# A four-stage transformer kernel: order of the first loads, place and size of the modulation products, and who sends the first maxima

## The diff under test

1. SP's first list: `w_ada[0]` is loaded in two pieces, sections 0 and 1 first, sections 2 to 5 behind the attention weights; `ld_const` counts three constants; `lowmask` and `wgate` have a semaphore of their own, `ld_route`. ACT starts the load of x's other batches only after its two weight copies. The projection copy is started by POOL behind its load of `w_ada[1]`.
2. PE makes only the first half of layer 0's modulation ahead; the second half and both gates come behind q and k tiles 0 to 3. DVE and ACT follow.
3. Halves of layers 1 and 2 are cut into twelve parts per layer (`MOD_PARTS`), one part at each of twelve successive places; each part is copied by DVE, and the sixth of a half is followed by the three DVE steps. Layer 1's start at place 0, layer 2's at place 21. The gates, and with them the loads behind them, and the skew products move later.
4. In all three layers `put_ones` comes ahead of the stacks on SP, and the first maxima are sent by ACT.

```diff
-SKEW_AT = [(0, 3, 0, "C"), (0, 3, 1, "A"), (0, 3, 1, "C"), (0, 3, 2, "A"), (1, 0, 1, "A"), (1, 0, 2, "A")]
+SKEW_AT = [(0, 3, 2, "A"), (0, 3, 2, "C"), (0, 3, 3, "A"), (0, 3, 3, "C"), (1, 0, 2, "C"), (1, 0, 3, "A")]
-MOD_AT = {(0, 0, "C"): [("M", (1, 0))], (0, 1, "C"): [("M", (1, 1))], (0, 2, "C"): [("G", (1, 0))], (0, 3, "A"): [("G", (1, 1))],
-          (1, 2, "C"): [("M", (2, 0))], (1, 3, "C"): [("M", (2, 1))], (2, 0, "C"): [("G", (2, 0))], (2, 1, "A"): [("G", (2, 1))]}
+MOD_PARTS = [(half, s, c) for half in range(2) for s in range(2) for c in range(KC)]
+MOD_AT = {}
+for l_, first_ in ((1, 0), (2, 21)):
+    work_ = [("M", (l_,) + part_) for part_ in MOD_PARTS] + [("G", (l_, 0)), ("G", (l_, 1))]
+    for i_, w_ in enumerate(work_):
+        at_ = first_ + i_ - (i_ >= 12)
+        MOD_AT.setdefault(divmod(at_ // 3, TT) + ("ABC"[at_ % 3],), []).append(w_)
...
# SP
-            load_ada(sp, 0)
+            load_ada(sp, 0, "ld_ada0", slice(0, 2 * C))
...
             load_attention_weights(0)
+            load_ada(sp, 0, "ld_adar", slice(2 * C, MOD))
             for dst, src in ((lowmask[:, :, :], a["lowmask"][:, 0]), (wgate[:, :, :], a["w_gate"].rearrange("c p e -> p c e"))):
-                sp.dma_start(dst, src).then_inc(S["ld_const"], 16)
+                sp.dma_start(dst, src).then_inc(S["ld_route"], 16)
...
+                sp.wait_ge(S["oT_ones"], l + 1)
+                put_ones(0)
+                put_ones(1)
                 stack(B * l, 0)
                 stack(B * l, 1)
                 stack(B * l, 2)
-                sp.wait_ge(S["oT_ones"], l + 1)
-                put_ones(0)
-                maxima(G0, 0)
-                put_ones(1)
# POOL
             pool.wait_ge(S["gate_mm"], 2)
-            load_ada(pool, 1)
+            load_ada(pool, 1, "ld_ada1")
+            pool.dma_start(wpd..., a["wproj"]...).then_inc(S["ld_dense"], 16)
# PE, in start()
                     for tile in range(QT - 1):
                         qk_tile(it, tile)
+                    if l == 0:
+                        pe.wait_ge(S["ld_adar"], 32)
+                        modulation_half(1, bank_free("M", (0, 1), "md_step", 6))
+                        for u in range(2):
+                            modulation_gate(0, u, bank_free("G", (0, u), "gate_cp", u + 1))
...
-            modulation(0)
-            pe.wait_ge(S["ld_const"], 16 * 6)
+            pe.wait_ge(S["ld_ada0"], 32)
+            modulation_half(0, 2)
+            pe.wait_ge(S["ld_const"], 16 * 3)
# ACT
-            act.dma_start(xres[:, TT:B * TT, :], a["x"][1:B]...).then_inc(S["ld_x"], 16)
-            act.dma_start(wpd..., a["wproj"]...).then_inc(S["ld_dense"], 16)
...
             qkv_weights_high(0)
-            gate_out(0, 0, 3)
-            gate_out(0, 1, 4)
+            act.dma_start(xres[:, TT:B * TT, :], a["x"][1:B]...).then_inc(S["ld_x"], 16)
...
+                    if l == 0:
+                        for u in range(2):
+                            gate_out(0, u, BANK[when[0], "G", (0, u)])
                     maxima_out(0)
+                    act.wait_ge(S["nmT_ready"], G + 1)
+                    for e in range(2):
+                        at = HALF * e + KMAX
+                        act.dma_start(qs[at:at + 2, 0, 0:2, :].bitcast(F32), nmT[HG * e:HG * e + HG, :].bitcast(F32)).then_inc(S["nm_ld0"], 16)
                     high_part(it, QT - 1)
# DVE
-            dve.wait_ge(S["ld_const"], 16 * 6)
...
             layernorm(1, 0, 0, EPS[0], "abcdefgh")
...
-            modulation_columns_out(0, 0, 2)
-            modulation_columns_out(0, 1, 5)
+            dve.wait_ge(S["ld_const"], 16 * 3)
+            modulation_half_out(0, 2)
...
+            def modulation_part_out(l, half, s, c, bank_):
+                ...
+                V.tensor_copy(raw[:, s, c, :], ps[:, bank_, 0:B]).then_inc(S["md_part"], 1)
+                if i % 6 == 5:
+                    dve.wait_ge(S["md_part"], n + 1)
+                    modulation_done(k, raw[:, 0, :, :], raw[:, 1, :, :])
```

More of the change, by code:

```diff
@@ L185, in banks @@
             take(phase, "P", tile)
+        if l == 0:
+            take(phase, "M", (0, 1))
+            for u in range(2):
+                take(phase, "G", (0, u))
         for g in range(2):
@@ L884, in _, with modulation_part, modulation_half @@
             pe.wait_ge(S["silu_done"], 2)
[L887 to L897, removed]
-                    for c in range(KC):
[L899 to L905, removed]
-                                ins = mm(ps[CR * r:CR * r + CR, to, q:q + B], ada[0:k, kc, sec * C + 2 * P:sec * C + C], silu[0:k, kc, :],
-                                         start=(kc == 0), stop=(kc == KC - 1), tile_position=(0, CR * r))
+            def modulation_part(l, half, s, c, to, q):
+                sec = 3 * half + s
+                for kc in range(KC):
+                    k = CW + (kc == KC - 1)
+                    if c < 2:
+                        ins = mm(ps[:, to, q:q + B], ada[0:k, kc, sec * C + c * P:sec * C + c * P + P], silu[0:k, kc, :],
+                                 start=(kc == 0), stop=(kc == KC - 1))
+                    for r in range(REP if c == 2 else 0):
+                        ins = mm(ps[CR * r:CR * r + CR, to, q:q + B], ada[0:k, kc, sec * C + 2 * P:sec * C + C], silu[0:k, kc, :],
+                                 start=(kc == 0), stop=(kc == KC - 1), tile_position=(0, CR * r))
+                return ins
+            def modulation_half(half, to):
+                for s in range(2):
+                    for c in range(KC):
+                        ins = modulation_part(0, half, s, c, to, (s * KC + c) * B)
                 ins.then_inc(S["mod_mm"], 1)
@@ L1363, in _ @@
                     rotation()
-                reads = {}
+                reads = {} if l else {2: ("md_step", 3)}
                 attention_work(l, 0, False, True, reads)[0]()
@@ L1490, in layernorm_out @@
                     else:
+                        if i == 0 and c == 0:
+                            act.wait_ge(S["md_step"], 6)
                         if i == B:
@@ L1752, in _, with modulation_done @@
             layernorm(1, 0, 0, EPS[0], "abcdefgh")
[L1754 to L1758 removed]
+            def modulation_done(k, shift, scale):
+                l, half = divmod(k, 2)
                 part = tk[:, 0, :, :].rearrange("p t e -> p (t e)")[:, 0:KC * B].rearrange("p (c b) -> p c b", c=KC)
@@ L1763, in modulation_columns_out, with modulation_half_out @@
                 for to, at in ((modcol[:, l, s + 1, :, :], o), (part, o + KC)):
-                    V.scalar_tensor_tensor(out=to, in0=tp[:, s + 1, :, :], scalar=1.0, in1=cols[:, l, at:at + KC].unsqueeze(2).to_broadcast([P, KC, B]),
+                    V.scalar_tensor_tensor(out=to, in0=scale, scalar=1.0, in1=cols[:, l, at:at + KC].unsqueeze(2).to_broadcast([P, KC, B]),
                                            op0=ALU.add, op1=ALU.mult).then_inc(S["md_step"], 1)
                 dve.wait_ge(S["md_step"], 3 * k + 2)
-                V.tensor_tensor(modcol[:, l, s, :, :], part, tp[:, s, :, :], ALU.add).then_inc(S["md_step"], 1)
-            modulation_columns_out(0, 0, 2)
-            modulation_columns_out(0, 1, 5)
+                V.tensor_tensor(modcol[:, l, s, :, :], part, shift, ALU.add).then_inc(S["md_step"], 1)
+            def modulation_half_out(half, bank_):
+                dve.wait_ge(S["mod_mm"], half + 1)
+                tp = ps[:, bank_, 0:2 * KC * B].rearrange("p (s c b) -> p s c b", s=2, c=KC)
+                modulation_done(half, tp[:, 0, :, :], tp[:, 1, :, :])
+            def modulation_part_out(l, half, s, c, bank_):
+                i = MOD_PARTS.index((half, s, c))
+                n, k = 12 * (l - 1) + i, 2 * l + half
+                raw = tk[:, 1:3, :, :].rearrange("p a t e -> p (a t e)")[:, 0:2 * KC * B].rearrange("p (s c b) -> p s c b", s=2, c=KC)
+                dve.wait_ge(S["mod_mm"], 2 + n + 1)
+                if i % 6 == 0:
+                    dve.wait_ge(S["md_step"], 3 * k)
+                V.tensor_copy(raw[:, s, c, :], ps[:, bank_, 0:B]).then_inc(S["md_part"], 1)
[4 more added lines that the diff above has]
+            modulation_half_out(0, 2)
             V.memset(oT[CW:CW + 2, KC - 1, :], 1.0).then_inc(S["oT_ones"], 1)
@@ L1974, in others @@
                         elif kind == "M":
-                            modulation_columns_out(*arg, BANK[when[0], "M", arg])
+                            modulation_part_out(*arg, BANK[when[0], "M", arg])
                         elif kind == "X":
@@ L1992, in start @@
                         low_part(it, tile)
+                    if l == 0:
+                        modulation_half_out(1, BANK[when[0], "M", (0, 1)])
                     for g in range(2):
```

35 lines of the change are left out of this document (15 added, 20 removed).

## The program it belongs to

```
mod = silu(cond) @ w_ada + b_ada                     # [4, 6*288]: per layer six sections of 288
shift1, scale1, gate1, shift2, scale2, gate2 = split(mod, 6)
h = layernorm(x) * (1 + scale1) + shift1             # modulation 1
q, k, v = split(h @ w_qkv + b_qkv)                   # 16 heads of 18
x = x + gate1 * (softmax(q @ k^T / sqrt(18)) @ v @ w_proj + b_proj)
h = layernorm(x) * (1 + scale2) + shift2             # modulation 2
x = x + gate2 * mlp(h)        # layer 0: top 2 of 4 experts by w_gate; layers 1, 2: one dense MLP
```

## The kernel as it stood

| | us |
|---|---|
| median of 3 runs | 1844.39 (1844.32 to 1848.53) |
| the profiled execution | 1841.18 |
| its span | 1839.4 |
| start to first score of layer 0 | 83.5 |
| batch 0 of layer 0, first score to the next batch's | 117.2 |

### Its profile

The page is one execution under the profiler, slowest core; times in us unless marked ns, Lnnn a source line. Parts: engine busy times, 40 slices in busy tenths (PEclk is TensorE's granted clock), DMA queues, the critical chain, the costliest instruction groups (busy, mean ns, idle before and its releaser), DMA issues.

```text
span 1839.4 us, 27843 instructions
## 1 busy us (share of the span) xinstructions
PE 1629.4 (89%) x9533; PEld 1070.0 (58%) x9533; DVE 1105.5 (60%) x2216; ACT 942.8 (51%) x1698; POOL 604.9 (33%) x1344
## 2 busy tenths in 40 slices
PE   5598999989888999898588999999995799998998
PEld 4364355544577988787343544458963444543897
DVE  3544576765545545566487777744545687785544
ACT  2143554555655656464155675564422566677443
POOL 1034555565534665665641655010000000000100
PEclk9677998989999999999688999999996899999999
DMA  7334433342426454451523223130003222232000
GB/s 211 118 82 134 125 126 117 106 153 78 163 96 211 150 192 150 128 179 59 163 62 104 73 71 96 36 115 10 1 1 104 83 89 86 76 101 69 17 27 27
DMA packets 100497, 183.44 MB, mean 100 GB/s; under 512 B 11968, under 2 KB 54347, under 8 KB 100244
## 3 DMA queue, kind: packets, MB, share of 16 engines
q1 hardware_dynamic: 89828, 146.02, 25.0%
q0 software_dynamic: 8112, 32.21, 5.7%
q10 hardware_dynamic: 2416, 3.42, 0.6%
HBM read 133.18 MB, written 60.05 MB: 105 GB/s over the span
## 4 chain that ended last, share of the span: by engine, by line
PE 62%; DMA 12%; DVE 7%; ACT 6%; issue 5%; SPq 4%; POOL 3%; ACTq 0%; DVEq 0%; POOLq 0%
PE ps L1255 13%; PE ps L1266 13%; PE ps L1122 6%; PE ps L1111 6%; DMA qk_rows<-qk 5%; PE ps L1001 4%; PE ps L1008 3%; PE ps L1098 3%; PE ps L1052 3%; DVE mx L1908 2%; SPq L489 2%; DMA w2raw<-in_w 2%; ACT pT L1521 2%; DMA ks<-qk_rows 1%; PE ps L1022 1%
## 5 line engine op out<-in xcount | busy, mean ns | idle before, releaser
L1908 DVE TENSOR_REDUCE mx<-ps 128x1 f32<-128x512 f32 x768 | 483.1, 683 | 110.8 <-PE ps L1098 107.9
L1521 ACT ACTIVATE pT<-ps 128x512 f32<-128x512 f32 x768 | 410.8, 602 | 255.9 <-PE ps L1111 254.9
L1098 PE MATMUL ps<-ks,qs 54*128 54x512 f32 x768 | 296.0, 498 | 75.9 <-DMA ks<-qk_rows 69.4
L1111 PE MATMUL ps<-qs,ks 56*128 56x512 f32 x768 | 277.2, 466 | 20.8 <-DMA qs<-nmT 17.2
L1842 DVE TENSOR_TENSOR gl<-gf,gh 128x512 fp32r<-128x512 f32 x171 | 118.8, 695 | 195.2 <-ACT gh L1437 194.3
L1111 PEld LDWEIGHTS ps<-qs,ks 56*128 56x128 f32 x768 | 121.4, 195 | 176.8 <-issue 112.0
L1122 PE MATMUL ps<-pT,vaug 128*32 128x512 f32 x1536 | 215.6, 630 | 6.6 <-ACT pT L1521 6.6
L738 POOL TENSOR_SCALAR nwp<-mvp 128x4 f32<-128x4 f32 x21 | 4.4, 212 | 652.6 <-DVE mvp L1746 652.4
L1266 PE MATMUL ps<-w2h,gh 128*128 128x288 f32 x684 | 206.3, 302 | 3.8 <-DVE tmpx L1942 1.9
L1266 PE MATMUL ps<-w2l,gh 128*128 128x288 f32 x684 | 202.5, 296 | 0.0
L1266 PE MATMUL ps<-w2h,gl 128*128 128x288 f32 x684 | 201.9, 295 | 0.0
(11 more groups left out here) (287 smaller groups left out, 3119.5 us busy)
## 6 DMA issues: line engine op xcount, KB each, us to landing
qk_rows<-qk SPq DMA_DIRECT2D x96, 252.0 KB
w1raw<-in_w SPq DMA_DIRECT2D x39, 576.0 KB, 4.3
w2raw<-in_w SPq DMA_DIRECT2D x39, 432.0 KB, 4.9
qs<-qk_rows SPq DMA_DIRECT2D x96, 144.0 KB
ks<-qk_rows SPq DMA_DIRECT2D x96, 144.0 KB
expert_out<-expert_out POOLq DMA_DIRECT2D x8, 1152.0 KB, 8.1
htok<-expert_rows SPq DMA_DIRECT2D x11, 768.0 KB, 6.6
qs<-qk_rows SPq DMA_DIRECT2D x96, 72.0 KB
```

Of the source, the lines that this page charges most:

```text
L1098: ins = mm(bank(n), qs[at:at + KMAX, buf, h // 2, qt * P:(qt + 1) * P], ks[at:at + KMAX, buf, h // 2, :], start=True, stop=True, tile_posi ...
L1111: ins = mm(bank(n), ks[at:at + KROW, b % 2, h // 2, kt * P:(kt + 1) * P], qs[at:at + KROW, b % 2, h // 2, :], start=True, stop=True, tile_ ...
L1521: A(pT[:, kt % 2 * HG + i, :], bank(BANK[when[0], "score", (g, kt, i)]), ACT.Exp, scale=SCALE).then_inc(S["exp_done"], 1)
L1908: V.tensor_reduce(mx[:, g % NG, qt, column(i):column(i) + 1], bank(BANK[when[0], "max", (g, qt, i)]), AX.X, ALU.max).then_inc(S["mx_done"], 1)
```

## Measured

Change in run time: -1.2%.

The kernel after takes 1823.4 us (median of 4 runs, 1818.8 to 1830.9) against 1844.6 before: a ratio of 0.9884, 95% interval 0.9843 to 0.9925. In a second group of runs it was 0.9905 (0.9867 to 0.9943). The prediction was 1817, between 1800 and 1834. The sum came out 6 us too good, and its terms missed by more than that, in both directions.

What follows compares the result with a forecast made beforehand. Until the first score at 83.5 us, the layer norm held behind SP's loads, then stores, loads and maxima; after it, PE. Terms -17.6 - 4.1 + 5.9 - 11.6 = -27.4 from 1844.4 gave 1817 us, range 1800 to 1834.

Steps and rivals of the forecast that it cites:

- Front: Start of the kernel: layer norm waits for x alone and one modulation block leaves its chain, -17.6 us.
- Second half and gates: Behind q/k tile 3: their 7 to 12 us fit PE's 11.3 us wait for the first stack, 0.
- First maxima: First scores of each layer: ACT sends the maxima's row earlier than SP; -2.2 layer 0, -1.9 layer 2, -4.1 us together.
- Collisions: POOL's earlier loads beside tile 2's store and stack 1 slow both by 2.95 us each, +5.9 us.
- first rival: At the start, POOL's moved loads cost stack 1 and stack 2 10.0 us each; 1831 us, chance 0.16.
- Small parts: Batch 0 of layer 0: modulation parts between dense products keep the granted clock up, 105.6 against 117.2, -11.6 us.
- second rival: Batch 0 of layer 0: parts don't lift the clock, group 0 never rises from low; 1829 us, chance 0.14.
- the stall of 12.67 for a row: Maxima's row behind a stack, beside POOL's skew loads: 12.67 us, expected to vanish as skew loads come later.
- slower rival: Groups 0 to 2 of batch 0: parts hold the clock at 1.2 GHz, +41; 1870 us, chance 0.03.

Runs made afterwards that it cites:

- e7: The kernel after with no modulation parts in group 0 of batch 0, placed two by two in groups 1 and 2 instead; ratio to the kernel before 0.9897.
- e2: e1 with the first maxima's row and the transfers of ones back on SP behind stack 2; ratio to the kernel before 0.9975.
- e1: The kernel after with later modulation back in whole halves and skew products back at the places of the kernel before; 1830.5 us, ratio 0.9944.
- e8: e7 with POOL's loads held until stack 2 has landed; 1810.7 us, ratio to the kernel before 0.9844.
- e12: The kernel after with only the projection copy and the clearing behind it held until stack 2 has landed; ratio to the kernel before 0.9899.
- e9: e1 with the skew products alone at the later places of the kernel after; 1828.6 us, ratio to the kernel before 0.9926.
- e5: The kernel after, unchanged, run again in one group with e6; ratio to the kernel before 0.9905.
- e6: e1, unchanged, run again in one group with e5; ratio to the kernel before 0.9957.
- e10: e8 with each layer's twelve parts put back into two whole halves at the same places; ratio to the kernel before 0.9831.
- e4: e1 with POOL's loads held until stack 1 has landed; ratio to the kernel before 0.9962.

## Review

### Why the prediction was right, and where it was not

**Front, -17.6: right.** The maxima start 18.6 us sooner (18.9 to 20.0 in the other profiles with the new order of loads, but for e7's). The weights landed for ACT at 11.97 and the low weights ended at 19.1; they are what the first modulated tile waits for, "just in time" as worked out.

**Second half and gates, 0: right.** They end 2.6 us before stack 0 is there.

**First maxima, -4.1: right where it was counted, but not all of it lasts.** It was counted at the fourth score, and there it came out: from stack 1 to the fourth score layer 0 takes 12.6 us instead of 14.5 (74.38 - 61.77, 85.08 - 70.56), 1.9 less where 2.2 was worked out; layer 2 takes 12.5 instead of 14.7, 2.2 less where 1.9 was worked out; layer 1 takes 13.3 against 13.1. Over whole runs the edit is worth 4.7 (+-3.4, e2 against e1). In layer 2 nothing of it lasts: the first score comes 5.2 us sooner after the maxima, and group 1's does not (39.5 against 39.2), since group 0 then ran at 0.75 instead of 0.88. Why its clock was lower is not settled.

**Collisions, +5.9: the term was mis-sized.** It should have been about 10: 9.8 in the profile of after, and, for e7's collision one transfer earlier, 11.5 at the first score and 12.1 +-9.5 over whole runs between e7 and e8. The step that failed is the choice between two prices, 2.95 us for each of two transfers (a store beside POOL's gathers) and 10.0 (a row behind a stack beside POOL's load). "The nearer in kind" was taken for a store to a store. What counted was the neighbour: a bulk load from POOL beside a transfer that is asked for later. The store, asked for before the load, took 6.32 against 6.07 (7.58 in e12); the stack, asked for five microseconds after it, moved nothing until most of it had passed, and e7's store, asked for 1.3 us after it, took 17.8. Two such collisions, as in the first rival, there were not: stack 2 was covered, with no wait over 0.6 us for its maxima in group 0.

**Small parts, -11.6: the step failed, though the edit is worth about that.** "I expect the granted clock to stay up there" did not hold: batch 0 ran at 0.74 and 0.75, and the bounds that I had set for being wrong (over 112 us, a clock of 0.77 or less) were passed in both profiles of after. That was the second rival, for batch 0. In group 0 of after the clock fell soon after the first part began (72.68): by single microseconds it stood at 1.00 from 69 to 73, with PE busy 0.56 to 0.89 of each, then at 0.59 and 0.50 with PE busy 1.00. Windows of after, the first from the first score on:

```profile
70.00:75.00 5.00, 4.00 (x15) 2.44 (x14) 4.93 (x11) 2.96 (x4) 0.00 (x0) 0.82 0.22 79
75.00:80.00 5.00, 5.00 (x43) 4.01 (x42) 3.05 (x9) 0.61 (x2) 0.00 (x0) 0.50 0.55 162
...
90.00:95.00 5.00, 5.00 (x22) 4.33 (x22) 2.71 (x6) 1.75 (x4) 2.13 (x4) 0.50 0.00 0
95.00:100.00 5.00, 5.00 (x28) 2.78 (x32) 0.27 (x2) 0.28 (x1) 2.82 (x8) 0.50 0.01 2
100.00:105.00 5.00, 5.00 (x79) 3.18 (x80) 4.09 (x13) 2.17 (x4) 3.20 (x9) 0.95 0.00 0
```

That is the lower level, 1.2 GHz, with PE busy 5.00 of 5.00 from 75 on, until the clock comes back past 100. The parts are not its only cause, since e8's group 0 has none and ran at 0.69, nor do they force it down, since the same parts ran at 1.00 in e8's group 1 and a whole batch 0 with after's parts took 109.9 in e12. The sum took layer 2's batch 0, which ran at 0.90, for layer 0's without its extra work; the clock was not the same, and what sets it from run to run stays open. The edit paid elsewhere: it also moved the skew products, and that takes away PE's wait for POOL's reflections in batch 1 (e9), which the prediction did not look at; the stall of 12.67 for a row it did foresee, and no wait for a row is left in after's batch 0 (in e9 5.3 us are, so it is not the skew places alone that take it away). What it did not foresee is that PE waits there 3.2 us for skew weights that now land late, besides 5.4 for batch 1's first stack. Of the 9.0 +-7.5 between e5 and e6 the places of the skew products may account for some 5 or 6 (14.1 less the mean of 9.2 and 7.8, with an interval about as wide). Whether the rest belongs to the splitting stays open; at the places of e8 and e10 the splitting made no difference clear of the noise (0.9844 and 0.9831, each in its own group).

So -27.4 was forecast, and the runs gave -21.3 and, in the second group, -16.8 (+-6.7). The range held in part by luck, because errors cancelled: in the profiles the collision cost 4 more and batch 0 lost 6 to 8.5 where 11.6 were to be won, but 6 us came back in batches 1 and 2 that nobody had counted, and the front won one more. Nor does that close the account: for the pair of profiles it comes to -10.2, not -21.3. After's profiled run was its slowest, and batch 0 with the same parts took 109.9 in e12's, the fastest of its four runs; how long batch 0 is in the runs between, no trace shows.

One reading in the working was off, and it doesn't enter the sum: the parts and gates stand at 26 of the 48 places, not at 34, so by its own price the slower rival's +41 would have been +31.

### What to carry to other kernels

A bulk load that is moved to another issuer "to be out of the way" is priced by what is asked for behind it in the next ten microseconds, whoever asks (SP's stack in after, ACT's row in e4): here 1944 KB in front of the stack that PE waits for, with a copy and a clearing behind them, cost 10 of the 18.6 us that the better order had won (8 for the 1944 KB alone, e12). Holding them until the urgent transfers had landed, with the work that needs them placed later, won that back (ratio 0.9844). A gain at the first score is worth only what is left of it one group later, so follow it to the next stage before it is counted. An edit of places moves more than it names: look at each thing that its table moves, and compare whole runs in one group, since batch 0 with the same parts took 109.9 in one profile and 125.7 in another.

### What the runs showed of the hardware that was not expected

The mean granted clock of one kernel on one core ranges from 0.920 to 0.934 over 35 runs, and the time by 26 us, of which the line through them puts 20 down to the clock. While POOL's `w_ada[1]` moved (6.9 KB packets of some 510 ns) SP's queue, asked later, moved nothing for four microseconds; in e8, where nothing of POOL's moved from 46 to 50 us, it moved 420 packets of up to 2 KB at some 95 ns each.
